# Perceiver layer: block-diagonal keys of four tiles and the rows of ones on ScalarE, first low rows on VectorE, and new orders on all engines

## The chip, the cores and the metric

The kernel runs on one core of one Trainium2 chip. The metric is device time in microseconds. The kernel before takes 262.01 us (median of 3 runs, 261.78 to 262.47).

## The reference

Input x is 32 x 64 x 128, so 16 tiles of 128 rows (two batches each), which the kernel takes in 8 pairs. Three residual stages follow each other, each behind a layer normalisation:

```python
# 1 causal cross attention, 16 heads of 8; only the first 64 context rows are seen
logits = einsum('bqhd,bkhd->bhqk', qh, kh) / sqrt(8); causal mask; softmax
x = x + (einsum('bhqk,bkhd->bqhd', attn, vh)) @ Wo + bo
# 2 linear attention, 128 features per head
q_p = elu(q @ proj_h) + 1;  k_p = elu(k @ proj_h) + 1
kv = einsum('bhnf,bhnd->bhfd', k_p, v);  attn = (q_p @ kv) / (q_p @ k_sum + 1e-8)
x = x + attn @ W_out.T + b_out
# 3 feed-forward with blockwise FP4 rounding of inputs and weights (blocks of 16)
x = x + fp4_linear(silu(fp4_linear(x, w_gate)) * fp4_linear(x, w_up), w_down)
```

## The kernel before

A helper function per step and per tile t (0 to 15) or pair p (0 to 7) exists for each engine, and each engine runs them in an order written out as a list at the end of its section; semaphores tie the engines together. Names begin with x (cross attention), l (linear attention), f (feed-forward) or q (FP4 rounding: qx of the input, qh of the hidden rows). What one engine finds ahead in its list it must finish first, so the lists set everything.

Cross attention of a pair: normalise (GpSimd `x_norm`), transpose (`x_inT`), project queries and keys (`x_q`, `x_k`), spread the keys into a block-diagonal tile `kblk` in which each head's keys keep their own 8 rows and are zero elsewhere (GpSimd `x_kblk`, two products of 128x512 per tile; the first by VectorE), scores (`x_scores`, L564), maximum and subtraction on VectorE, exponential on ScalarE (L879), transpose (`x_probT`), output product (`x_o`, L590), its scaling (`x_on`), transpose (`x_onT`, ScalarE's copy `xonT` L890), output projection and sum. The six tiles 0 to 5 run ahead of everything else, in the head of the program.

Linear attention of a pair: normalise (`ln`), transpose, project queries and keys (`l_qk`) and copy them out of the bank FA twice, as `high` (rounded to the matmul format, L902) and `full` (L903); GpSimd subtracts to `low` (L409). SyncE copies rows of `high` twice and of `low` once into the stacked operand `st`, four groups g of 32 rows, 12 copies in a pair (`l_place`). Rows 0 to 31 of `st` hold ones and are written once. Ten feature products per pair (`l_feature(p, c)`, L647 and L652) multiply `st` with the stacked projection `pst`, which `p_high` (ScalarE, L971) and `p_stack` (VectorE, L1269) make from it; each is followed by ScalarE's exponential (`ebuf`, L921) and VectorE's minimum and maximum (`kp`, `qp`, L1107). `l_kvT`, `l_kv`, `l_oT`, `l_o`, `l_an`, `l_anT`, `l_out` finish the stage.

Feed-forward of a tile: `f_gate` and `f_up` (L727, L737), `f_tanh`, `f_silu`, `f_h`, FP4 rounding over VectorE and GpSimd (`q_scales`, `q_divide`, `q_exponent`, `q_round`), transpose `f_hqT` (L747), `f_down` (L752) and `f_out`. The last pair's input (`own_round(7, "qx")`, tile `fy`) and the last tile's hidden rows (`own_round(15, "qh")`, tile `hy`) are rounded by VectorE alone. The weights are rounded once in the head (`w_divide`, `w_exponent` on VectorE, `w_round`, `w_back` on GpSimd, L456 to L462). Idle products (`busy_first`, `busy_last`, L771) stand where TensorE would wait.

A PSUM bank is handed on by `take(bank, event, value)`: the next writer of FA, LA, XA, XS or LF waits until the last reader is done. The feed-forward steps and `l_qk` share FA.

## Time and profile before

| | |
|---|---|
| median of 3 runs | 262.01 us |
| profiled execution, whole time | 265.29 us |
| its span (first to last instruction) | 263.5 us |
| TensorE busy | 242.4 us (92%) |
| VectorE busy | 216.4 us (82%) |
| ScalarE busy | 181.4 us (69%) |
| GpSimd busy | 201.4 us (76%) |
| mean granted TensorE clock | 0.987 of full |

### The profile page before, as it was taken

The numbers are of one execution on the slowest core, as the hardware profiler recorded it, in microseconds if no ns is written. First come the engines' busy times: TensorE is split into PE (matmuls) and PEld (weight loads), VectorE is DVE, ScalarE is ACT, GpSimd is POOL, SyncE is SP. The second block draws the span as 40 slices with busy tenths as digits, with TensorE's granted clock in tenths as the row PEclk, the third lists the DMA queues.
The fourth block names the chain that finished last, engine by engine and source line by source line (L and its number), as shares of the span: only waits on it lengthen the run. The fifth ranks groups of instructions, "written<-read, shape, count | busy, mean of one in ns | idle before, by whom it ended". The sixth has DMA issues, their size and how long they took to land.

```text
span 263.5 us, 8600 instructions
## 1 busy us (share of the span) xinstructions
PE 242.4 (92%) x3224; PEld 175.0 (66%) x3224; DVE 216.4 (82%) x437; ACT 181.4 (69%) x316; POOL 201.4 (76%) x307
## 2 busy tenths in 40 slices
PE   7869797889999999999999999999999999987876
PEld 3436576775788777869787778887668577534435
DVE  5896848877799599889889899887899999689690
ACT  2263558697999858998888689877888876431201
POOL 5958879969938568878679968987893886995850
PEclk9999979999999999999999999999999999999997
DMA  7910004004002201300410013103204100000001
GB/s 228 399 74 2 2 22 101 2 12 96 16 2 63 62 2 44 83 2 20 102 24 2 2 34 89 25 2 71 52 22 95 49 4 0 22 0 0 22 1 41
DMA packets 8569, 12.50 MB, mean 47 GB/s; under 512 B 1872, under 2 KB 4816, under 8 KB 8400
## 3 DMA queue, kind: packets, MB, share of 16 engines
q1 hardware_dynamic: 8240, 11.62, 16.2%
q8 instruction: 26, 0.43, 0.7%
q10 hardware_dynamic: 288, 0.33, 0.5%
q14 instruction: 15, 0.12, 0.2%
HBM read 4.60 MB, written 1.05 MB: 21 GB/s over the span
## 4 chain that ended last, share of the span: by engine, by line
PE 53%; POOL 18%; DVE 13%; issue 13%; ACT 1%; DMA 1%; POOLq 0%; DVEq 0%; ACTq 0%
PE LA L681 5%; PE LF L647 4%; PE LF L652 4%; PE LA L663 4%; PE XA L590 4%; PE XS L577 3%; PE FA L752 3%; PE FA L737 2%; PE LA L693 2%; PE XS L564 2%; POOL fh L415 2%; POOL kblk L383 2%; PE FA L727 2%; POOL wy L458 2%; PE FA L747 2%
## 5 line engine op out<-in xcount | busy, mean ns | idle before, releaser
L921 ACT ACTIVATE ebuf<-LF 128x1024 f32<-128x1024 f32 (+1 forms) x74 | 61.8, 843 | 9.9 <-PE LF L652 5.6
L1107 DVE SCALAR_TENSOR_TENSOR kp<-ebuf,LF 128x1024 f32<-128x1024 f32 (+1 forms) x38 | 36.9, 983 | 4.1 <-ACT ebuf L921 3.8
L1107 DVE SCALAR_TENSOR_TENSOR qp<-ebuf,LF 128x1024 f32<-128x1024 f32 (+1 forms) x36 | 34.4, 968 | 5.3 <-ACT ebuf L921 4.5
L383 POOL TENSOR_TENSOR kblk<-kT,con 128x512 f32<-128x512 f32 x31 | 32.1, 1062 | 0.2 <-ACT kT L863 0.2
L647 PE MATMUL LF<-pst,st 128*128 128x512 f32 x60 | 25.2, 484 | 1.0 <-DVE pst L1269 0.9
L652 PE MATMUL LF<-st,pst 128*128 128x256 f32 x112 | 23.1, 318 | 1.1 <-DVE qp L1107 0.9
L771 PE MATMUL LF<-idle 128*128 128x512 bf16 x77 | 22.3, 408 | 1.0 <-POOL idle L465 1.0
L652 PEld LDWEIGHTS LF<-st,pst 128*128 128x128 f32 x112 | 16.1, 189 | 7.6 <-issue 6.3
L415 POOL TENSOR_TENSOR fh<-fh,fu 128x352 f32<-128x352 f32 x14 | 13.3, 950 | 6.8 <-DVE fh L1241 6.7
L590 PEld LDWEIGHTS XA<-vb,probT 128*64 128x64 f32 x512 | 15.6, 138 | 3.9 <-issue 2.5
L879 ACT ACTIVATE prob<-prob 128x512 f32<-128x512 f32 (+1 forms) x16 | 13.5, 843 | 6.8 <-DVE prob L1072 6.6
L681 PE MATMUL LA<-qp,kv 128*32 128x128 f32 x512 | 17.3, 275 | 0.5 <-issue 0.3
L663 PE MATMUL LA<-kp,va 128*32 128x128 f32 x512 | 17.3, 276 | 0.0
L1066 DVE TENSOR_REDUCE xmax<-XS 128x16 f32<-128x512 f32 (+1 forms) x13 | 11.6, 889 | 6.7 <-PE XS L564 6.5
L435 POOL TENSOR_TENSOR hy<-hy,he 128x352 f32<-128x352 f32 x15 | 14.2, 950 | 3.6 <-DVE he L1171 3.5
L590 PE MATMUL XA<-vb,probT 128*64 128x18 f32 x512 | 16.4, 212 | 0.6 <-DVE xall L1092 0.4
L681 PEld LDWEIGHTS LA<-qp,kv 128*32 128x32 f32 x512 | 13.1, 109 | 5.3 <-issue 4.6
L663 PEld LDWEIGHTS LA<-kp,va 128*32 128x32 f32 x512 | 13.1, 109 | 3.2 <-issue 2.2
L965 ACT ACTIVATE hqT<-FA 128x384 f32<-128x384 f32 x14 | 7.0, 498 | 11.8 <-PE FA L747 11.8
L440 POOL TENSOR_TENSOR hy<-hy,he 128x352 f32<-128x352 f32 x15 | 14.1, 937 | 1.2
L885 ACT ACTIVATE probT<-XS 128x1024 f32<-128x1024 f32 x13 | 13.3, 1026 | 2.0 <-PE XS L577 1.8
L409 POOL TENSOR_TENSOR low<-full,high 128x512 fp32r<-128x512 f32 x8 | 10.2, 1280 | 5.7 <-ACT full L903 5.7
(208 smaller groups left out, 664.2 us busy)
## 6 DMA issues: line engine op xcount, KB each, us to landing
st<-high SPq DMA_DIRECT2D x64, 64.0 KB, 2.0
st<-low SPq DMA_DIRECT2D x32, 64.0 KB, 2.0
kp<-in_stacked SPq DMA_DIRECT2D x1, 1024.0 KB, 9.3
out<-xall SPq DMA_DIRECT2D x7, 128.0 KB, 2.0
xall<-in_x SPq DMA_DIRECT2D x1, 768.0 KB, 5.6
cT<-in_ctxT SPq DMA_DIRECT2D x1, 768.0 KB, 7.2
wcat<-in_ffn SPq DMA_DIRECT2D x1, 576.0 KB, 11.6
ws<-in_w SPq DMA_DIRECT2D x1, 384.0 KB, 3.9
```

The source lines that it names most:

```text
L383: pool.tensor_tensor(*own_keys(p, s, b), ALU.mult).then_inc(sem["x_kblk"], 1)
L415: pool.tensor_tensor(fh[:, t % 2, :], fh[:, t % 2, :], fu[:, t % 2, :], ALU.mult).then_inc(sem["f_h"], 1)
L435: pool.tensor_tensor(y, y, e, ALU.add).then_inc(sem[q + "_t"], 1)
L440: pool.tensor_tensor(y, y, e, ALU.subtract).then_inc(sem[q + "_q"], 1)
L590: last = pe.matmul(XA[half[b], at:at + 2 * EXTRA], probT[:, hp, j, :, :].rearrange("p s q -> p (s q)"), vb[:, p % 2, 2 * s + b, hp, :], st ...
L647: last = pe.matmul(bank, st[:, p % 2, g, 2 * P + P * s:3 * P + P * s], pst[:, g, :, :], start=True, stop=True)
L652: last = pe.matmul(bank[:, 2 * P * i:2 * P * i + 2 * P], pst[:, h // CH, h % CH, :], st[:, p % 2, h // CH, 0:2 * P], start=True, stop=True)
L663: last = pe.matmul(l_bank(t)[32 * j:32 * j + 32, P * a:P * a + P], va[:, p % 2, s, h, :], kp[:, s, h, :], start=True, stop=True)
L681: last = pe.matmul(l_bank(t)[32 * j:32 * j + 32, P * a:P * a + P], kv[:, s, h, :], qp[:, h, cols(s)], start=True, stop=True)
L771: pe.matmul(bank, idle[:, :], idle[:, 0:1].to_broadcast([P, 512]), start=True, stop=True)
L921: act.activation(e, banks, ACT.Exp, scale=1.0 / E).then_inc(sem["l_e"], 1)
L1107: dve.scalar_tensor_tensor(out=dst[:, 512 * units[0]:512 * units[0] + 512 * len(units)], in0=e, scalar=E, in1=banks, op0=ALU.min, op1=ALU. ...
```

## The change

Five edits and new lists.

- Pairs 1 and 2 (tiles 2 to 5, `SCALED`): no `kT` copy and no GpSimd products. ScalarE's `x_kscaled(p)` writes `kblk` straight from the bank, head by head: 8 instructions of 128x256, each with the head's mask as per-partition scale and the masked bias as per-partition bias (eight more columns of the first weight array).
- The ones in `st`: a ScalarE copy of 32x4096 with scale 0 and bias 1 instead of a VectorE memset.
- Pair 0's `low`: VectorE subtracts straight from the bank FA (`l_low_first`); `full` of pair 0 isn't written.
- SyncE copies `high` of groups 0 and 1 first, then `low` of both; all stores of the output stand behind the last `l_place`, and the store of tile 14 stands ahead of those of pairs 5 and 6.
- The lists of all engines are new, with 34 instead of 26 idle products ahead of the features and 46 instead of 51 behind them. `f_gate` of a tile now stands ahead of its `f_up`.

The counters of `kT` and `kblk` are recounted for the pairs that still use them (`plain`, `spread`).

```diff
-W1, W2 = 3 * D + 2, 6 * D
+W1, W2 = 3 * D + 2 + HP, 6 * D
...
+SCALED = (1, 2)
...
+        bk_heads = ws1[:, 3 * D + 2:3 * D + 2 + HP]
...
+        def plain(n):
+
+            return sum(p not in SCALED for p in range(n))
+
+        def spread(n):
+
+            return sum(0 if t // 2 in SCALED else 2 for t in range(n)) - 1
...
-                    own = slice(32 * g, 32 * g + 32)
                     for c in (1, 2):
                         sp.dma_start(st[32 * c:32 * c + 32, p % 2, g, :].bitcast(F32),
-                                     high[own, :].bitcast(F32)).then_inc(sem[f"l_g{g}"], 16)
-                    if g == 0:
-                        sp.wait_ge(sem["l_low"], p + 1)
-                    sp.dma_start(st[96:128, p % 2, g, :].bitcast(F32),
-                                 low[own, :].bitcast(F32)).then_inc(sem[f"l_g{g}"], 16)
+                                     high[32 * g:32 * g + 32, :].bitcast(F32)).then_inc(sem[f"l_g{g}"], 16)
+                    if g == 1:
+                        if p == 0:
+                            sp.wait_ge(sem["l_low_first"], 1)
+                        else:
+                            sp.wait_ge(sem["l_low"], p)
+                    for n in (() if g == 0 else (0, 1) if g == 1 else (g,)):
+                        sp.dma_start(st[96:128, p % 2, n, :].bitcast(F32),
+                                     low[32 * n:32 * n + 32, :].bitcast(F32)).then_inc(sem[f"l_g{n}"], 16)
...
+            l_place(0); l_place(1); l_place(2); l_place(3); l_place(4); l_place(5); l_place(6); l_place(7)
+            f_store(0); f_store(1); f_store(2); f_store(3); f_store(4); f_store_last(14); f_store(5); f_store(6)
...
-            x_rstd(0); x_kblk(0); x_kblk(1); x_kblk(2); x_kblk(3); x_rstd(1); x_norm(1); x_rstd(2); x_norm(2)
...
+            x_rstd(0); x_kblk(0); x_kblk(1); x_rstd(1); x_norm(1); x_rstd(2); x_res(0); x_norm(2); x_res(1)
+            l_rstd(0); l_norm(0); w_round(); w_back(); x_kblk(6); x_res(2); x_kblk(7); x_rstd(3); x_norm(3)
...
+                if p in SCALED:
+                    take("FA" if p < EARLY else "XA", "x_kscaled", SCALED.index(p) + 1)
+                else:
+                    take("FA" if p < EARLY else "XA", "x_kT", plain(p + 1))
                 pe.matmul(k_bank(p)[:, 0:2 * P], Wk, cT[:, tiles(p), :, :].rearrange("p t b k -> p (t b k)"),
                           start=True, stop=True).then_inc(sem["x_k_psum"], 1)
 
@@ -549,7 +567,10 @@
                 pe.wait_ge(sem["x_qT"], p + 1)
                 if t == 0:
                     pe.wait_ge(sem["x0_kblk"], 1)
-                pe.wait_ge(sem["x_kblk"], 2 * t + 1)
+                if p in SCALED:
+                    pe.wait_ge(sem["x_kscaled"], SCALED.index(p) + 1)
+                else:
+                    pe.wait_ge(sem["x_kblk"], spread(t + 1))
...
+            def x_kscaled(p):
+                act.wait_ge(sem["x_k_psum"], p + 1)
+                act.wait_ge(sem["k_loaded"], 16)
+                act.wait_ge(sem["w1_loaded"], 16)
+                if p > 1:
+                    act.wait_ge(sem["x_s_psum"], 2 * (p - 1))
+                for h in range(HP):
+                    last = act.activation(kblk[:, p % 2, :, h, :], k_bank(p)[:, 0:2 * P].rearrange("p (j k) -> p j k", j=4),
+                                          ACT.Identity, scale=hm8[:, h:h + 1], bias=bk_heads[:, h:h + 1])
+                last.then_inc(sem["x_kscaled"], 1)
...
-                act.wait_ge(sem["l_low"], p)
+                if p == 1:
+                    act.wait_ge(sem["l_low_first"], 1)
+                elif p > 1:
+                    act.wait_ge(sem["l_low"], p - 1)
                 for g in range(G):
                     act.wait_ge(sem[f"l_g{g}"], 48 * p)
                 act.activation(high[:, :], FA[:, :], ACT.Copy).then_inc(sem["l_high"], 1)
-                act.activation(full[:, :], FA[:, :], ACT.Copy).then_inc(sem["l_full"], 1)
+                if p > 0:
+                    act.activation(full[:, :], FA[:, :], ACT.Copy).then_inc(sem["l_full"], 1)
...
+            def st_ones():
+                act.wait_ge(sem["k_loaded"], 16)
+                act.activation(st[0:32, :, :, :].rearrange("p i g c -> p (i g c)"),
+                               con[0:32, IDENT + P - 1:IDENT + P].to_broadcast([32, 8 * G * P]), ACT.Copy, bias=1.0,
+                               scale=0.0).then_inc(sem["ones_made"], 1)
...
+            x_k(0); x_inT(0); x_v(0); x_q(0); x_kscaled(1); x_exp(0); x_kscaled(2); p_high(); x_inT(1); x_exp(1)
...
+            def l_low_first():
+                dve.wait_ge(sem["l_high"], 1)
+                dve.tensor_tensor(low[:, :], FA[:, :], high[:, :].bitcast(F32), ALU.subtract).then_inc(
+                    sem["l_low_first"], 1)
...
-            def st_ones():
-                dve.memset(st[0:32, :, :, :].bitcast(F32), 1.0).then_inc(sem["ones_made"], 1)
...
+            x_stats(0); masks(); x_norm_first(); x_stats(1); x_kblk_first(); x_max(0); x_sub(0); x_stats(2)
...
+    w1 = np.concatenate([part("L0_xattn_Wq"), part("L0_xattn_Wk"), by_parity, column("bq"), column("bk"),
+                         np.where(own > 0, column("bk"), np.float32(0))],
```

ScalarE in the head, before: from the exponential of tile 0 (`prob`) on; `kT` are plain keys, `qT` queries, `probT` transposed probabilities, `vb` values, `xonT` the transposed output of a pair.

```order
L879 ACTIVATE prob<-prob 128x16x32
L863 ACTIVATE kT<-XA,ws 128x256
L872 ACTIVATE vb<-LA 64x32x8 x2
L863 ACTIVATE kT<-XA,ws 128x256
L879 ACTIVATE prob<-prob 128x1024
L845 ACTIVATE inT<-XA 128x256
L885 ACTIVATE probT<-XS 128x32x32
L853 ACTIVATE qT<-XA,ws 128x256
L885 ACTIVATE probT<-LF 128x32x32
L845 ACTIVATE inT<-XA 128x256
L890 ACTIVATE xonT<-XA 128x256
```

ScalarE in the head, after; `kblk` are the block-diagonal keys of pairs 1 and 2 (the eight of pair 1 stand just ahead of this piece), `qp<-kp,con` is the high part of the projection, and `st<-con` the ones.

```order
L913 ACTIVATE prob<-prob 128x16x32
L895 ACTIVATE kblk<-XA,ws,con 128x4x64 x8
L1016 ACTIVATE qp<-kp,con 128x2048
L868 ACTIVATE inT<-XA 128x256
L913 ACTIVATE prob<-prob 128x1024
L876 ACTIVATE qT<-XA,ws 128x256
L919 ACTIVATE probT<-XS 128x32x32
L919 ACTIVATE probT<-LF 128x32x32
L906 ACTIVATE vb<-LA 64x32x8 x2
L1008 ACTIVATE st<-con 32x4096
L906 ACTIVATE vb<-XA 64x32x8 x2
```

Two `kT` rows went, sixteen `kblk` rows came, the high part moved up from behind the first `high` copy, and the ones stand between two `vb`; `xonT` of pair 0 follows two rows later.

TensorE at the last feature products (those that read `st` and `pst`), before; `LA` rows belong to linear attention, `FA` rows to the feed-forward part.

```order
L652 MATMUL LF<-st,pst 128x256 x4
L747 MATMUL FA<-con,hy 128x128 x3
L663 MATMUL LA<-kp,va 32x128 x16
L652 MATMUL XS<-st,pst 128x256 x4
L671 MATMUL LA<-con,kvT 128x128 x4
L752 MATMUL FA<-dwT,hqT 128x128 x6
L681 MATMUL LA<-qp,kv 32x128 x16
L727 MATMUL FA<-fwT,fxT 128x352
L681 MATMUL LA<-qp,kv 32x128 x16
L771 MATMUL LF<-idle 128x512 x3
L693 MATMUL LA<-con,loT 64x36 x16
```

TensorE at the same place, after.

```order
L676 MATMUL LF<-st,pst 128x256 x4
L676 MATMUL XS<-st,pst 128x256 x4
L776 MATMUL FA<-dwT,hqT 128x128 x6
L687 MATMUL LA<-kp,va 32x128 x16
L771 MATMUL FA<-con,hy 128x128 x3
L695 MATMUL LA<-con,kvT 128x128 x4
L771 MATMUL FA<-con,hy 128x128 x3
L742 MATMUL FA<-con,fy 128x128 x2
L705 MATMUL LA<-qp,kv 32x128 x16
L751 MATMUL FA<-fwT,fxT 128x352
L705 MATMUL LA<-qp,kv 32x128 x16
L761 MATMUL FA<-fwT,fxT 128x352
```

Ahead of the last feature product (`XS<-st,pst`) now stand the gates and ups of tile 11; behind it come the down product (`FA<-dwT,hqT`) and the transposes (`FA<-con,hy`) that stood ahead of it, and between the two `LA<-qp,kv` and the `LA<-con,loT` stand gate and up of tile 12 instead of idle products.

TensorE's last rows, before.

```order
L771 MATMUL LF<-idle 128x512 x12
L747 MATMUL FA<-con,hy 128x128 x3
L747 MATMUL XA<-con,hy 128x128 x3
L771 MATMUL LF<-idle 128x512
L752 MATMUL FA<-dwT,hqT 128x128 x3
L752 MATMUL XA<-dwT,hqT 128x128 x3
```

TensorE's last rows, after.

```order
L795 MATMUL LF<-idle 128x512 x13
L771 MATMUL FA<-con,hy 128x128 x3
L795 MATMUL LF<-idle 128x512 x2
L776 MATMUL FA<-dwT,hqT 128x128 x3
L771 MATMUL XA<-con,hy 128x128 x3
L795 MATMUL LF<-idle 128x512 x2
L776 MATMUL XA<-dwT,hqT 128x128 x3
```

Tile 14's down product (`FA<-dwT,hqT`) stands ahead of the transpose of tile 15 (`XA<-con,hy`) instead of behind it.

## Rows read from the trace of the kernel before

**Rows 1.** Stretches: time, busy by engine (instructions), granted clock, DMA share, GB/s.

```profile
core 0: us, PE busy (x) PEld busy (x) DVE busy (x) ACT busy (x) POOL busy (x), PEclk, DMA share, GB/s
44.50:66.70 22.20, 20.36 (x297) 15.05 (x297) 16.81 (x35) 17.59 (x35) 19.66 (x30) 1.00 0.19 44
66.70:88.50 21.80, 21.60 (x337) 17.64 (x334) 18.31 (x33) 20.78 (x35) 16.52 (x26) 1.00 0.15 33
...
200.00:223.00 23.00, 21.83 (x283) 16.07 (x281) 21.54 (x42) 18.70 (x31) 16.23 (x25) 1.00 0.14 34
```

**Rows 2.** Chain of waits, 85 to 130 us, shares by line.

```profile
by line: PE LF L652 10.2%; PE LA L681 9.1%; PE LF L647 8.7%; PE LA L663 6.7%; PE XS L577 6.1%; PE XS L564 5.7%; PE FA L737 5.7%; PE LA L693 4.5%; PE XA L590 4.4%; PE LA L671 3.9%; PE FA L727 3.2%; PE FA L752 3.0%; PE XA L541 2.7%; PE FA L62
```

**Rows 3.** Chain of waits, head: start, us, what.

```profile
31.10 0.94 POOL ln L348
...
39.77 2.61 POOL wy L456
...
42.45 4.58 POOL wy L458
...
49.22 2.06 POOL kblk L383 x2
```

**Rows 4.** Timeline, first 50 us: start, length, engine, line, tiles, idle before.

```profile
9.83 3.47 DVE L1274 MEMSET st<- 32x4096 f32 x1 [0.80 <-issue]
...
13.23 0.62 DVE L1066 TENSOR_REDUCE xmax<-XS 128x16 f32<-128x512 f32 x1
...
25.80 0.38 ACT L890 ACTIVATE xonT<-XA 128x256 f32<-128x256 f32 x1 [3.79 <-PE XA L599]
...
35.78 0.60 ACT L902 ACTIVATE high<-FA 128x512 fp32r<-128x512 f32 x1 [0.68 <-PE FA L624]
...
41.33 3.19 DVE L1269 SCALAR_TENSOR_TENSOR pst<-kp,qp 128x2048 fp32r<-128x2048 f32 x1
...
44.58 0.73 PE L647 MATMUL LF<-pst,st 128*128 128x512 f32 x2 [0.87 <-DVE pst L1269]
...
46.43 2.05 PE L590 MATMUL XA<-vb,probT 128*64 128x18 f32 x64 [0.45 <-DVE xall L1092]
```

**Rows 5.** One stretch of the head, columns as in rows 1.

```profile
30.00:35.00 5.00, 3.36 (x15) 2.78 (x15) 2.58 (x3) 2.50 (x4) 5.00 (x5) 0.76 0.00 2
```

**Rows 6.** ScalarE groups by form, first 60 us: busy us, mean ns.

```profile
L921 ACT ACTIVATE ebuf<-LF 128x1024 f32<-128x1024 f32 x5 | 5.1, 1025 | 2.5 <-PE LF L647 2.3
...
L971 ACT ACTIVATE qp<-kp,con 128x2048 fp32r<-128x2048 f32 x1 | 2.0, 1990 | 0.0
...
L845 ACT ACTIVATE inT<-XA 128x256 f32<-128x256 f32 x4 | 1.5, 380 | 1.8 <-PE XA L514 1.8
L863 ACT ACTIVATE kT<-XA,ws 128x256 f32<-128x256 f32 x3 | 1.4, 472 | 0.1
...
L903 ACT ACTIVATE full<-FA 128x512 f32<-128x512 f32 x2 | 1.2, 598 | 0.0
```

**Rows 7.** Timeline of the tail, last feature product to last output.

```profile
221.71 1.22 DVE L1107 SCALAR_TENSOR_TENSOR qp<-prob,XS 128x1024 f32<-128x1024 f32 x1 [0.15 <-ACT prob L921]
...
232.61 0.23 POOL L335 TENSOR_SCALAR frs<-fmv 128x2 f32<-128x2 f32 x1
...
239.59 0.42 DVE L1211 TENSOR_TENSOR fy<-fy,fsc 128x256 f32<-128x256 f32 x1
...
243.95 0.83 PE L727 MATMUL FA<-fwT,fxT 128*128 128x352 f32 x2 [0.44 <-DVE xall L1252]
...
245.31 0.52 DVE L1241 SCALAR_TENSOR_TENSOR fh<-fth,FA 128x352 f32<-128x352 f32 x1 [1.51 <-ACT fth L954]
...
256.08 0.53 DVE L1211 TENSOR_TENSOR hy<-hy,hsc 128x352 f32<-128x352 f32 x1
...
259.69 1.49 PE L752 MATMUL XA<-dwT,hqT 128*128 128x128 f32 x6
...
261.21 0.29 DVE L1258 TENSOR_TENSOR xall<-XA,xall 128x128 f32<-128x128 f32 x1 [0.99 <-PE XA L752]
```

290 lines of the change are left out of this document (143 added, 147 removed).

## The prediction

> **What bounds the kernel now.** I read three views in this order: the busy times by stretch, then the chain of waits, then the timeline at both ends. In the stretches [rows 1] the reader sees that from 66.7 us on a round of ten feature products (one pair of tiles) takes about 22 us and TensorE is busy for nearly all of it (21.60 of 21.80 us), while VectorE and ScalarE have one to three microseconds of slack each. The chain from 85 to 130 us [rows 2] names TensorE lines and almost nothing else. So between about 67 and 205 us only TensorE work counts, and an edit elsewhere is worth something only if it lets TensorE start its full stretch earlier or shortens what follows it. The first round, 44.5 to 66.7 us, has 1.84 us of idle TensorE (22.20 less 20.36), and the last round before the end, 200 to 223 us, has VectorE at 21.54 of 23.00 us: there two engines bind together [rows 1].
>
> The head is different. From 29 us to 64 us the chain is GpSimd's: normalisation, the rounding of the weights (2.61 and 4.58 us) and the block-diagonal keys, 1.03 us each [rows 3]. TensorE idles beside it and its granted clock falls to 0.76 in 30 to 35 us, after a stretch in which it waited [rows 5]. The first feature product starts at 44.58 us, and the output product of pair 2 (L590) stands behind it, at 46.43 us, and takes 2.05 us [rows 4]. The tail, 222.93 us (end of the last feature product on VectorE) to 263.5 us, is a latency chain over all engines [rows 7].
>
> The profiled execution took 265.29 us for a span of 263.5 us, and the median of the timed runs is 262.01 us. I work out a difference on the profiled timeline and take it off the median.
>
> **The change, part by part: the head.** Keys of tiles 2 to 5. Removed are 8 GpSimd products of 1.03 us, 8.2 us [rows 3], and two ScalarE copies of kT of 0.47 us [rows 6]. Added are 16 ScalarE instructions of 128x256. The nearest rows are 0.380 us for a plain 128x256 read of a bank and 0.472 us for one with a column of biases [rows 6]. The new ones have a column of biases and a column of scales. I take 0.47 us each from the nearest row, since successive ones overlap a little: 7.5 us. The ends are 0.38 (6.1 us in all) and 0.472 plus once more the 0.092 us between the two rows, 0.564 (9.0 us).
>
> The Trainium skill, "ScalarE: Activation LUTs", section "What ACT_TABLE_LOAD costs", says that each per-partition pointer operand adds about 93 ns, and that back-to-back instructions overlap by about as much. The two rows differ by 92 ns, so the trace agrees for one such operand; by that rule the second operand and the overlap cancel and an estimate is also about 7.5 us. It speaks against the change, for 16 small instructions pay the fixed part 16 times.
>
> Ones. VectorE's memset of 32x4096 at 9.83 us takes 3.47 us, and the first maximum waits for it until 13.23 us [rows 4]. It goes. ScalarE gets a 4096-element instruction: from 512 (0.598) to 1024 elements (1.025) a row costs 0.83 ns per element, so from 1.99 us at 2048 [rows 6] I reach 3.7 us; ends 3.47 (what VectorE needed) and twice 1.99.
>
> First low rows. GpSimd's 1.28 us subtraction and one ScalarE copy of 0.598 us [rows 6] go; VectorE does one of about 0.7 us behind the output of pair 1.
>
> ScalarE's sum is 7.5 + 3.7 - 0.94 - 0.60 = +9.7 us, in a head where it had been waiting most of the time. What is queued behind them decides. Laying the new ScalarE order out from the end of the first query copy (9.85 us in the old layout), with 8 x 0.47, one exponential, 8 x 0.47, the 1.99 us high part, three small ones, two 1.02 us probability copies, a value copy, the ones and another value copy, the transposed output xonT of pair 0 begins at about 29.9 us against 25.80 [rows 4]: 4.1 us later. TensorE's transposes and out projection of pair 0 wait for it, and behind them the normalisation on GpSimd. Two things give some back. That normalisation was stretched by a GpSimd pair of instructions at 31.10 us, and the late ones no longer have keys ahead of them; I put l_norm(0) 2.7 us later. But the new TensorE order also asks for tiles 4 and 5 ahead of the first query/key projection, so `high` comes at about 39.6 instead of 35.78 us [rows 4]. The low rows then follow the output of pair 1, the first copies into `st` end near 46 us, and TensorE puts L590 of pair 2 (2.05 us) ahead of the first feature product, which I place at 48.1 us. With the 2.05 us of work already done the like-for-like time before is 44.58 + 2.05 = 46.63, so the head ends 1.5 us late.
>
> Weights. GpSimd has 9.5 us less to do before them, and `p_stack` moves away from them. Before, the 4.58 us instruction at 42.45 us ran beside the 3.19 us one on VectorE at 41.33 [rows 3, 4], while its twin of the same size took 2.61. The Trainium skill, "SBUF — State Buffer", section "SBUF: two separate sides", says a VectorE instruction with two SBUF inputs and a GpSimd one that reads SBUF exclude each other for a whole instruction; by that rule the 4.58 falls to 2.6, and the trace's pair agrees. The rounding should end near 42 us instead of 49.2 us, where two keys begin [rows 3]. This takes away waits of the first round: of its 1.84 us of idle TensorE I count 1.0 us. The head's net loss is 0.5 us.
>
> **The middle.** The two orders do the same TensorE work by the first product of round 1 up to one piece each way, and in later rounds the new one holds f_down back and brings gates and ups forward. By the last feature product the new order leaves for later f_down(3) (1.5 us), two transposes (0.5 each) and one kvT (1.08), and has one gate (0.8) more: 2.8 us less, so TensorE issues it 0.5 - 2.8 = 2.3 us earlier. VectorE, however, has to do f_silu(11) and the scales and exponents of qx 6 before it, some 2.3 us in the fullest stretch [rows 1], and f_out(3), which waits for f_down(3) behind the last product on TensorE. From TensorE's issue to VectorE's end it took 2.3 us before; with f_down(3) and f_out(3) between it takes 1.6 more, and with the 2.3 us not hidden at all 3.9 more. I take 2.3, nearer the lower end since two thirds of that work are small pieces beside waits, and the end of the last feature product stays at 222.93 us.
>
> **The tail**, by five marks [rows 7]. To the last variance on GpSimd (232.61): the new order puts gate and up of tile 12 and f_down(4) ahead of the transpose of pair 7, and a q_exponent and q_scales ahead of VectorE's part: +1.8. From there to the end of fy (240.01): one more f_out and one silu ahead, +0.4. From fy to the silu of tile 14 (245.31): before, the gate could start at 243.95 only when f_down(5) and its output had freed the bank; now both are done first, so the gate follows in about 1.1 us and VectorE has one scales/exponent pair to do: -2.3. From there to the end of the last hy (256.61): the same chain with f_out(6) now inside it, +0.1. From hy to the last output (261.50): tile 14's transpose and down product no longer stand ahead of tile 15's, whose down product began at 259.69: -1.6. Sum -1.6 us. The stores moved on SyncE wait for outputs that are ready; a store costs SyncE some 0.4 us and two stand ahead of the last, all in the 3 us between the outputs of 14 and 15, so I cost them at nothing (at most 0.8 if that gap closes).
>
> Forecast: 262.01 + 0 - 1.6 = 260.4 us.
>
> **Rivals.**
> (B) It cancels. VectorE, at 94% in 200 to 223 us [rows 1], takes the 2.3 us of pulled-forward work one for one beside f_out(3): the tail then starts 1.6 us later and ends where it did: 262.0. For it speaks the full stretch, against it the slack of 10 to 15% that VectorE has in the earlier rounds.
> (C) ScalarE becomes the bound of the head, slower. The 4.1 us by which xonT(0) is late come through whole, with nothing back in the first round: 4.1 instead of 0.5 us, 260.4 + 3.6 = 264.0. It decides once the first feature product starts later than about 49.5 us. For it: +9.7 us on one in-order queue, and a clock that falls when TensorE waits (0.76 [rows 5]). Against it: in the old head GpSimd, which is relieved, was last at nearly each step [rows 3].
> (D) GpSimd's relief counts in full: the 1.84 us of the first round all come back (0.84 more), and VectorE hides the pulled-forward work (1.6 instead of 2.3), so the last feature product ends 1.5 us earlier: 258.9. For it: the chain of the old head is GpSimd's [rows 3]; against it: from 67 us on GpSimd isn't on the chain at all [rows 2].
>
> **How the numbers follow.** Forecast 0.42, B 0.15, C 0.25, D 0.18. A difference of 0.3%, 0.8 us, is about what can be told from none. Faster is the forecast and D, 0.60; same is B, 0.15; slower is C, 0.25. The likeliest case has its own range of 259.3 to 261.2; the range for 8 in 10 goes down past D by the lower price of the key instructions (16 x 0.09 = 1.4 us) and 0.1 us in each of seven rounds, to 256.8, and up past C by their higher price split with the waits, to 264.5.
>
> **What would show it.** The 16 key instructions at about 0.47 us apart and the ones at 3.7 us; xonT(0) near 30 us; the first feature product near 48 us, after L590 of pair 2; the last rounding product ending near 42 us; the last feature product on VectorE ending near 223 us; gate 14 about a microsecond behind fy; the last output about 38.9 us after the last feature product plus the store. The forecast is wrong if rounds in the middle take other than 22 us each (the new order then makes TensorE wait where nothing did), or if the first feature product comes after 49.5 or before 46 us.

## The result: 1.2% slower, and the profile after

| | before | changed |
|---|---|---|
| median, 4 runs each on one chip | 262.24 us (261.78 to 263.2) | 266.5 us (264.94 to 267.37) |
| ratio, 95% interval | | 1.0124 [1.0073, 1.0175] |
| again, beside later kernels | 263.42 us (25 runs) | 266.5 us (4 runs), 1.0122 [1.0047, 1.0197] |
| profiled execution, span | 265.29, 263.5 us | 267.13, 265.1 us |

The forecast was 260.4 us, the range ended at 264.5: the change went the other way. The profiled executions are only 1.84 us apart, since that of before was 3.0 us above its median. Medians of the kernel before move by up to 1.7 us between the groups of runs taken together, so below only ratios to the kernel before in the same group are compared.

The marks of the two traces (us; a pair starts with its first exponential of features; the marks of all kernels below were read in the same way):

| | before | changed |
|---|---|---|
| transposed output `xonT` of pair 0 | 25.80 | 29.46 |
| `high` of pair 0 | 35.78 | 41.36 |
| pair 0, pair 1 start | 45.3, 67.5 | 50.3, 71.5 |
| last feature product ends | 222.9 | 228.9 |
| last `frs`, end of `fy`, end of last `hy` | 232.6, 240.0, 256.6 | 239.0, 246.4, 260.6 |
| last output ends | 261.5 | 263.1 |

From the start of pair 1 to the end the changed kernel needs 191.6 us, before 194.0. So in these two traces the whole loss lies ahead of 71.5 us. The timeline of the changed kernel's head (start, length, engine, line, idle before), lines that answer to [rows 4]:

```profile
10.24 0.69 DVE L1111 TENSOR_REDUCE xmax<-XS 128x16 f32<-128x512 f32 x1 [1.82 <-PE XS L585]
...
17.24 0.47 PE L529 MATMUL XA<-con,xn 128*128 128x128 f32 x2 [2.20 <-ACT kblk L895]
...
24.33 3.62 ACT L1008 ACTIVATE st<-con 32x4096 fp32r<-32x4096 f32 x1
...
29.46 0.38 ACT L924 ACTIVATE xonT<-XA 128x256 f32<-128x256 f32 x1
...
31.92 1.33 DVE L1277 TENSOR_TENSOR wy<-wcat,wsc 128x1152 f32<-128x1152 f32 x1
...
32.09 1.23 POOL L350 TENSOR_SCALAR lrs<-lmv 128x2 f32<-128x2 f32 x1 [1.02 <-DVE lmv L1072]
33.29 0.80 POOL L351 TENSOR_TENSOR lrs<-lmv,con 128x2 f32<-128x2 f32 x1
34.17 1.23 POOL L357 TENSOR_TENSOR lrs<-lrs,con 128x2 f32<-128x2 f32 x1
...
36.51 0.44 PE L636 MATMUL FA<-con,ln 128*128 128x128 f32 x2 [2.21 <-POOL ln L363]
...
37.64 1.68 PE L585 MATMUL LF<-kblk,qT 64*32 64x512 f32 x16
...
41.36 0.60 ACT L939 ACTIVATE high<-FA 128x512 fp32r<-128x512 f32 x1 [3.99 <-PE FA L648]
...
49.55 0.73 PE L671 MATMUL LF<-pst,st 128*128 128x512 f32 x2
```

The maximum comes 3 us earlier, but `xonT` 3.7 us later; what of that is the keys and the ones is tried below. Then two things follow that I had not laid out. The three small GpSimd steps of `l_rstd(0)`, 1.14 us of work, take 3.26 us beside VectorE's `w_divide` and `w_exponent` (L1277 to L1285). And TensorE has two waits of 2.2 us, and in the stretches of both its granted clock is below 1.00 (columns as in [rows 1]; the clock is the third number from the right, and a value between 0.50 and 1.00 is a mean over time at either level):

```profile
15.00:20.00 5.00, 2.80 (x13) 2.23 (x13) 3.33 (x5) 5.00 (x8) 0.00 (x0) 0.75 0.00 0
20.00:25.00 5.00, 4.21 (x82) 3.22 (x80) 2.00 (x2) 3.85 (x7) 0.00 (x0) 0.91 0.00 0
...
35.00:40.00 5.00, 3.49 (x52) 1.52 (x53) 1.98 (x3) 0.68 (x2) 4.75 (x5) 0.79 0.01 3
40.00:45.00 5.00, 5.00 (x93) 4.00 (x92) 3.44 (x7) 2.67 (x4) 4.92 (x4) 0.86 0.16 39
...
49.50:70.70 21.20, 18.63 (x215) 13.21 (x211) 17.32 (x34) 17.47 (x33) 13.71 (x28) 1.00 0.15 36
```

GpSimd, relieved of the keys, does nothing at all from 15 to 25 us. The last line is the first round: TensorE has 2.57 us of idle time in it, against 1.84 us before [rows 1].

### The profile page after: what moved, and what is told of

It is laid out like the page before. It is cut to its first block, busy times and chain, and to the rows that moved or that the text cites. A ratio compares the mean times of both kernels' runs of the same rounds, so it can differ in the third digit from the quotient of the medians.

```text
span 265.1 us, 8602 instructions
## 1 busy us (share of the span) xinstructions
PE 242.6 (92%) x3221; PEld 174.6 (66%) x3227; DVE 211.2 (80%) x437; ACT 191.4 (72%) x330; POOL 189.7 (72%) x298
## 4 chain that ended last, share of the span: by engine, by line
PE 54%; POOL 13%; ACT 10%; DVE 9%; issue 9%; DMA 3%; SPq 1%; POOLq 0%; DVEq 0%; ACTq 0%
PE LA L705 5%; PE XA L611 4%; PE LF L671 4%; PE LA L687 4%; PE LF L676 4%; PE XS L598 3%; PE LA L717 3%; PE FA L761 2%; PE XS L585 2%; PE FA L776 2%; PE FA L751 2%; POOL hy L455 2%; POOL hy L450 2%; PE LA L695 2%; ACT kblk L895 2%
## 5 line engine op out<-in xcount | busy, mean ns | idle before, releaser
L398 POOL TENSOR_TENSOR kblk<-kT,con 128x512 f32<-128x512 f32 x23 | 24.0, 1069 | 0.7 <-DVE xn L1091 0.7
L671 PE MATMUL LF<-pst,st 128*128 128x512 f32 x60 | 23.5, 462 | 0.8 <-DMA st<-low 0.6
L676 PE MATMUL LF<-st,pst 128*128 128x256 f32 x112 | 23.5, 320 | 0.7 <-DVE qp L1157 0.3
L795 PE MATMUL LF<-idle 128*128 128x512 bf16 x74 | 21.2, 412 | 1.3 <-POOL idle L480 1.0
L401 POOL TENSOR_TENSOR xres<-xall,brow 128x256 f32<-128x256 f32 x8 | 5.9, 734 | 14.9 <-DVE brow L1314 14.9
L598 PE MATMUL XS<-con,prob 128*128 128x128 f32 x104 | 14.6, 286 | 0.3 <-ACT probT L919 0.3
L439 POOL TENSOR_TENSOR hy<-fh,hsc 128x352 f32<-128x352 f32 x15 | 11.8, 787 | 4.0 <-DVE hsc L1208 3.8
```

Of the source, the lines that this page charges most:

```text
L398: pool.tensor_tensor(*own_keys(p, s, b), ALU.mult).then_inc(sem["x_kblk"], 1)
L598: last = pe.transpose(bank[:, P * hp:P * hp + P], prob[:, t % 2, P * hp:P * hp + P], ident)
L671: last = pe.matmul(bank, st[:, p % 2, g, 2 * P + P * s:3 * P + P * s], pst[:, g, :, :], start=True, stop=True)
L676: last = pe.matmul(bank[:, 2 * P * i:2 * P * i + 2 * P], pst[:, h // CH, h % CH, :], st[:, p % 2, h // CH, 0:2 * P], start=True, stop=True)
L795: pe.matmul(bank, idle[:, :], idle[:, 0:1].to_broadcast([P, 512]), start=True, stop=True)
```

## Experiments

### Which half loses: heads and rests exchanged

h1: the lists of before up to `l_feature(1, 0)`, those of the changed kernel behind it. h2: the reverse.

> The old head (all lists up to the first feature product of round 1, with the old way of keys, ones and low rows) followed by the new lists for the rest. Theory H (the head alone loses): in the two profiles round 1 begins 4.1 us late and the end is 1.6 us late, so the new rest gains 2.5 us; expected 262.2 - 2.5 = 259.7 us, and round 1 beginning at 67.5 us as before. Theory O (the new orders of the middle and tail cost time on their own, hidden in one profile): 263 us or more.

> The new head with its new keys, ones and low rows, followed by the old lists for the rest. Theory H: round 1 begins at 71.5 us and everything behind follows as before, 262.2 + 4.1 = 266.3 us. Theory O: less than half of that, 264 us or below, since the loss would sit in the lists that are undone here.

Measured: h1 1.0051 [1.0008, 1.0094], pair 1 starts at 71.7 us, 191.6 us from there; h2 1.0357 [1.0296, 1.0417], pair 1 at 72.7, then 196.6. So neither is what theory H asked: h1 did not gain, and h2 lost more than twice the 1.5% that its theory gave it. On h1's TensorE list `x_probT(6)` had come to stand ahead of the first product of pair 1, and its profiled run had a low clock:

```profile
45.00:50.00 5.00, 4.56 (x71) 4.14 (x70) 3.54 (x9) 2.14 (x4) 4.92 (x4) 0.65 0.07 16
```

So I tried the seam again, mended (h3) and one pair earlier (h4).

```diff
-l_oT(0); x_probT(6); l_feature(1, 0); x_inT(5); l_inT(2)    # h1
+l_oT(0); l_feature(1, 0); x_inT(5); x_probT(6); l_inT(2)    # h3
```

> The head of the kernel before up to the first product of tile pair 1 and the changed kernel's order behind it, as in h1, but with the seam mended: on TensorE x_probT(6) stands behind l_feature(1, 0) and x_inT(5) instead of ahead of the product, and ScalarE reads in that order. Theory H (all of the loss lies in the head; from the first exponential of pair 1 the new order needs 191.6 us to the last output against 194.0): pair 1 starts near 67.6 us as in the kernel before, the last output ends near 259.5, and the time is 2.0 to 2.5 us under the kernel before, ratio 0.990 to 0.994. Rival S (the 2 us lost in h1 were not the seam but belong to the new rest, which needs what the new head leaves done): pair 1 again starts at 70 us or later and the ratio is 1.003 or more.

> The head of the kernel before up to the first product of pair 0 (GpSimd up to x_kblk(7)), and the changed kernel's order from there: the seam of h1 and h3 put one round earlier, with x_out(1) and x_o(2) behind the first product as in the kernel before. Theory H (the new order behind the first product is worth 2 to 3 us and only its head loses): first exponential at 43.5 to 45.3 us, pair 1 at 65 to 67 us, then 191.6 us, time 2 to 3 us under the kernel before, ratio 0.989 to 0.993. Rival S (what h1 and h3 lost is not the seam's place: the new order needs the state that its own head leaves): pair 2 at 93 us or later, ratio 1.000 or more.

Measured: h3 1.0075 [1.0033, 1.0118], h4 1.0076 [1.0033, 1.012]. In h3 pair 1 starts at 69.3 us but takes 26.0 us (23.8 in the changed kernel); in h4 pair 0 takes 25.8 us (22.2 in the kernel before). Neither confirms H, and both ratios are those of rival S: a list may need the state that its own head leaves (which pieces are done, who holds which bank). Which part of that state it is was not tried. The traces of h1, h3 and h4 say little on it, since all three have a granted clock of 0.65 to 0.67 from 45 to 55 us and of 0.66 already from 15 to 20 us, where their lists are those of before and the trace of before has 1.00. That h3 loses without the clock too is shown by its executions at a clock of 0.999 or 1.0: 263.38 to 265.63 us, against 261.63 to 261.76 of the kernel before at 1.0 in the same group.

For the comparison of the two rests the marks within one trace serve better: 191.5 to 191.7 us in ten traces with the rest of the changed kernel (its own, h1 and eight of the kernels below; e10 has 191.9, h3 and h4 with their seams 194.5 and 192.0), against 194.0, or 192.7 where the old tail ran at full clock (b3).

### One part of the change undone, or done alone

e1: the keys of tiles 2 to 5 back on GpSimd, in its idle stretch. e2: the ones by GpSimd there. e10: the ones by VectorE ahead of `x_max(0)` as before. b1, b2: the kernel before with only the keys, or only the ones, on ScalarE (b3 repeats b2 in more rounds).

```diff
 # e1
-SCALED = (1, 2)
+SCALED = ()
-x_rstd(0); x_kblk(0); x_kblk(1); x_rstd(1); x_norm(1); x_rstd(2); x_res(0)      # GpSimd
+x_rstd(0); x_kblk(0); x_kblk(1); x_kblk(2); x_kblk(3); x_rstd(1); x_norm(1); x_rstd(2); x_kblk(4); x_kblk(5); x_res(0)
 # b2
-x_kblk_first(); st_ones(); x_max(0)      # VectorE
+x_kblk_first(); x_max(0)
-x_inT(2); x_onT(0)                       # ScalarE
+x_inT(2); st_ones(); x_onT(0)
```

> The changed kernel with one part undone: keys of tiles 2 to 5 by GpSimd again, in the stretch of 12 to 29 us in which it stands idle, and two plain copies on ScalarE instead of 16. Theory A (ScalarE is the bound of the head): ScalarE loses 7.55 us and gets 0.94 back, the transposed output of pair 0 comes at 29.46 - 5 us or so, and what follows gains 3 us or more: 263.5 us or below. Rival G (the wait for the bias row, which blocks GpSimd until 28.8 us, and the stretched GpSimd steps behind it set the head): under 1 us gained, 265.5 us or more.

> The changed kernel with the ones written by GpSimd in its idle stretch ahead of the first residual sum. Theory A: the 3.62 us instruction stands straight between the output product of pair 0 and the value copy that its transpose waits for, so all 3.6 us come off the head until the next engine binds: 263.5 us. Rival G: no gain, 266 us.

> The changed kernel with one part undone: the ones again by VectorE's memset ahead of x_max(0), not by ScalarE. Theory A (in the changed head ScalarE is on the path, and 3.62 us less on it show): the first maximum waits to 13.2 us or later, but the first output transpose comes within 0.5 us of 29.46 or up to 2 us earlier, and the two groups of executions (a start at the lower level or not) fall together, as the memset covers the difference; ratio 1.005 to 1.010. Rival B (the early maximum is what carries the new head): xonT(0) 2 us or more later, ratio 1.016 or more.

> The kernel before with one part of the change: x_kscaled(1) and x_kscaled(2) on ScalarE (16 key instructions, 7.5 us, in place of two copies of 0.5 us) and x_kblk(2) to x_kblk(5) off GpSimd, in the old order. Theory K (in the head ScalarE is on the path and each key instruction ahead of the first output shows): the first output transpose xonT(0) comes 2 to 4 us later than 25.8 us and the time rises by 1 to 3 us, ratio 1.004 to 1.011. Rival G (GpSimd was the bound and its 8.2 us of relief outweigh it): xonT(0) within 1 us of 25.8 and the first product up to 1.5 us earlier, ratio 0.995 to 1.000.

> The kernel before with one part of the change alone: the ones by ScalarE behind x_inT(2), where it waited 3.79 us for the first output transpose, and no memset on VectorE. Theory A (VectorE's 3.47 us ahead of the first maximum lay on the path): the first maximum at 11 us instead of 13.23, xonT(0) 1 to 2.3 us earlier than 25.8, the time 1 to 2 us under the kernel before, ratio 0.992 to 0.997. Rival C (the old head is held elsewhere, and TensorE's earlier work ends in new waits, with a lower clock behind them or the start at the lower level coming through): ratio 0.999 to 1.008.

| kernel | ratio, 95% interval | xonT(0) | pair 1 starts |
|---|---|---|---|
| e1 keys back on GpSimd | 1.0056 [1.0013, 1.0098] | 27.98 | 69.6 |
| e2 ones on GpSimd | 1.011 [1.004, 1.018] | 31.40 | 72.2 |
| e10 ones back on VectorE | 1.0176 [1.0135, 1.0217] | 31.34 | 72.3 |
| b1 keys alone | 1.0355 [1.0277, 1.0432] | 36.63 | 76.9 |
| b2 ones alone | 0.9966 [0.9932, 1.0] | 24.20 | 64.5 |
| b3 = b2 again | 0.9969 [0.9934, 1.0005] | 24.04 | 64.3 |

The two parts have opposite signs. The ones on ScalarE gain about 0.3% alone (both intervals end at no change, so the size is weakly known). The changed kernel without them on ScalarE (e10) is 0.5% slower still, though the intervals overlap; its four executions lie within 0.7 us of each other, as theory A had it for the spread, but the ratio is rival B's. In b2 the instruction fills a wait that ScalarE had anyway (3.79 us, [rows 4]; 0.31 us is left of it):

```profile
10.81 0.69 DVE L1072 TENSOR_REDUCE xmax<-XS 128x16 f32<-128x512 f32 x1 [3.47 <-PE XS L564]
...
20.29 3.60 ACT L969 ACTIVATE st<-con 32x4096 fp32r<-32x4096 f32 x1
24.20 0.38 ACT L890 ACTIVATE xonT<-XA 128x256 f32<-128x256 f32 x1 [0.31 <-PE XA L599]
```

e2 gained nothing clear: ScalarE then waits 3.28 us for `x_v(2)` where the ones had stood, so they cost next to nothing at their place. Its later marks are those of a late start (below); the changed kernel in a late start has `xonT` at 31.73 us (a0). The keys lose in either order. Taken off ScalarE (e1), `xonT` comes 1.5 us sooner, not the 5 of theory A, pair 1 starts 1.9 us sooner, and the ratio falls by 0.7%, more than rival G allowed. So the keys are less than half of the 3.7 us by which `xonT` was late.

A third part was never tried alone: the new order of the head. e1 and b2 both have the keys on GpSimd and the ones on ScalarE and differ by the new lists and the first low rows, and e1's `xonT` is 3.8 us and its pair 1 5.1 us later than b2's. The next section takes back some of that.

In b1, where the 16 instructions stand at the place of the copies, `x_kscaled(1)` is ahead of the first query copy, which comes at 14.35 instead of 9.57 us; TensorE starves and its clock is at the lower level in whole stretches, where the same key product takes 1.22 instead of 0.60 us. The loss, 3.6%, is over three times the most that theory K had. The stretches of b1 (columns as above) and a wait in it:

```profile
10.00:15.00 5.00, 1.34 (x14) 0.59 (x15) 1.81 (x1) 4.82 (x12) 0.46 (x1) 0.86 0.88 357
15.00:20.00 5.00, 5.00 (x65) 2.17 (x66) 2.35 (x7) 0.63 (x1) 1.22 (x4) 0.50 0.01 3
...
25.00:30.00 5.00, 5.00 (x18) 3.44 (x17) 0.17 (x1) 2.79 (x5) 0.88 (x2) 0.50 0.00 0
```

```profile
24.48 1.22 PE L547 MATMUL XA<-cT,ws 128*128 128x256 f32 x2 [3.41 <-ACT kblk L889]
```

### The norm beside VectorE's large steps, and the clock behind the waits

```diff
 # e6, VectorE
-w_scales(); p_stack(); x_max(2); ...; l_stats(0); w_divide(); w_exponent(); x_max(4)
+w_scales(); p_stack(); w_divide(); w_exponent(); x_max(2); ...; l_stats(0); x_max(4)
 # c1, TensorE
-busy_first(9); x_inT(1); ...; x_k(3); l_inT(0)
+busy_first(16); x_inT(1); ...; x_k(3); busy_first(6); l_inT(0)
```

> The changed kernel with w_divide and w_exponent (2.85 us of VectorE over shared data) moved from behind l_stats(0) to behind p_stack, where VectorE waited 2.39 us. Theory N (GpSimd's three tiny steps of l_rstd(0) took 3.26 us instead of 1.13 because VectorE's three large steps ran beside them): they take 1.1 us again, ln is ready 1.5 to 2 us earlier, pair 1 starts 1.5 us earlier and the time falls by 1.5 us to a ratio of about 1.005 to 1.007. Rival C (TensorE's queue and not the norm bounds the stage up to the first product): the steps shrink, but pair 1 starts within 0.5 us of where it did and the ratio stays at 1.010 to 1.014.

> The changed kernel with idle products of TensorE added where its queue waited: 16 instead of 9 ahead of x_inT(1) (the wait there was 2.20 us, 7 more take about 2.1 us at the low level) and 6 ahead of l_inT(0) (the wait there was 2.21 us). Nothing else changes. Theory C: the clock no longer falls behind these waits, the score products of tiles 4 and 5 take 0.6 and 1.05 us instead of 0.61 and 1.68, the first exponential of pair 0 comes 1 to 1.5 us earlier, and the time is 1 to 1.5 us under the changed kernel. Rival F (the waits are data's and the clock follows something else): marks within 0.4 us of the changed kernel's, time the same; the added products may even cost 0.3 us where they overrun.

> The changed kernel itself, unedited, beside the next three on the same chip, for the clock and span of each of its executions. Theory C (part of the loss is TensorE's granted clock: the waits in the new head are followed by stretches at the lower level in nearly every execution, where the kernel before has executions without any): mean clock 0.987 to 0.994 in nearly all executions, none or few at 1.0, ratio 1.010 to 1.015. Rival: executions at 1.0 are as frequent as in the kernel before, and they are as far behind its executions at 1.0 as the medians are.

| kernel | ratio, 95% interval | high(0) | pair 1 | executions at clock 1.0 |
|---|---|---|---|---|
| a0 the changed kernel again | 1.0122 [1.0047, 1.0197] | 42.06 | 73.0 | 0 of 4 |
| e6 round early | 1.0026 [0.9988, 1.0065] | 37.39 | 67.1 | 1 of 10 |
| c1 more idle products | 1.0053 [1.0021, 1.0085] | 38.93 | 68.8 | 8 of 10 |

Both theories hold, and e6 gave more than I had asked of it; the kernel before had 10 of 25 executions at clock 1.0 beside a0. Moving two VectorE steps that nobody on the path waits for took 1.0 of the 1.2% back. In e6 the same three GpSimd steps, the score products and `high`:

```profile
31.82 0.23 POOL L350 TENSOR_SCALAR lrs<-lmv 128x2 f32<-128x2 f32 x1 [1.08 <-DVE lmv L1072]
32.01 0.20 POOL L351 TENSOR_TENSOR lrs<-lmv,con 128x2 f32<-128x2 f32 x1
32.29 0.71 POOL L357 TENSOR_TENSOR lrs<-lrs,con 128x2 f32<-128x2 f32 x1
...
35.24 1.05 PE L585 MATMUL LF<-kblk,qT 64*32 64x512 f32 x16
...
37.39 0.60 ACT L939 ACTIVATE high<-FA 128x512 fp32r<-128x512 f32 x1 [2.15 <-PE FA L648]
```

The steps are 2.1 us shorter (3.26 to 1.14), and with them goes TensorE's wait of 2.21 us and the low clock that followed it, another 1.5 us: from `xonT` to the first exponential it is 20.9 us in the changed kernel, 17.2 in e6. So with the keys and ones still on ScalarE and `xonT` 3.3 us later than in the kernel before, e6 starts pair 0 only 1.0 us later and pair 1 0.4 us earlier than it. c1 shows the clock by itself: filled with idle products the waits leave no low stretch, and the same score products are

```profile
36.78 1.05 PE L585 MATMUL LF<-kblk,qT 64*32 64x512 f32 x16
```

instead of 1.68 us. Nothing else was changed in c1, and its time fell by 0.7%. The low clock does not follow such a wait in every execution: in a0 the stretches behind the second wait are at 1.00 and those behind the first at 0.67, in h2 it is the other way about (1.00 behind the first, 0.66 behind the second). The wait of 2.21 us, less the fill, was still 0.90: idle products cost nothing where the queue waits anyway.

The Trainium skill, "SBUF — State Buffer", section "SBUF: two separate sides", says that a VectorE instruction with two inputs in SBUF and a GpSimd one that reads SBUF hold a shared port for a whole instruction and block each other. The trace agrees for `w_divide` (two inputs): `lrs` L350, begun beside it, took 1.23 us instead of 0.23. That the two steps behind it were stretched beside `w_exponent`, whose instructions have one SBUF input each, is in the rows too (0.80 and 1.23 instead of 0.20 and 0.71).

The same collision stood in the trace of before, where I had not looked at the lengths: `l_norm(0)` beside `w_divide`, 2.18 us where its kind takes 0.88.

```profile
29.44 1.35 DVE L1227 TENSOR_TENSOR wy<-wcat,wsc 128x1152 f32<-128x1152 f32 x1
...
29.86 2.18 POOL L348 TENSOR_SCALAR ln<-xall,lrs 128x128 f32<-128x128 f32 x2 [0.18 <-POOL lrs L342]
```

### Mending several places, and two kinds of start

```diff
 # e7: e1, e6, on VectorE l_feature(0, 0) ahead of x_ro(2); x_on(2), and on TensorE
-l_inT(0); x_scores(4); x_scores(5); l_qk(0); ...; busy_first(2); x_o(2); l_feature(0, 0)
+l_inT(0); l_qk(0); x_scores(4); x_scores(5); ...; busy_first(2); l_feature(0, 0); x_o(2)
 # e8: e6, x_res(0) behind x_norm(2), busy_first(16) ahead of x_inT(1)
 # e9: e8, busy_first(6) ahead of l_inT(0), and
-busy_first(8); x_v(0); x_k(0)
+busy_first(10); x_v(0); x_k(0)
```

> The changed kernel with four places of the head mended at once: the 16 key instructions of ScalarE back on GpSimd in its 14.9 us of idle time, w_divide and w_exponent behind p_stack, l_qk(0) ahead of the two score steps on TensorE, and x_o(2) with its two VectorE steps behind the first product of pair 0. Theory A (the loss is the sum of these places in the head's order): the first exponential of pair 0 at 45 to 46 us instead of 50.3, that of pair 1 at 67 to 68 instead of 71.5, time 3.5 to 4.5 us under the changed kernel, ratio 0.995 to 1.000. Rival D (the head is bound by data and TensorE's granted clock, and what is moved forward waits elsewhere): pair 1 starts at 69.5 or later, as with the keys alone, and the ratio is 1.005 or more.

> e6 (w_divide and w_exponent behind p_stack) with two additions: 7 more idle products ahead of x_inT(1), and x_res(0) behind x_norm(2) on GpSimd. Theory: e6 has left one wait of 2.18 us, with a granted clock of 0.84 and 0.82 behind it from 15 to 25 us; with that gone the first output transpose comes 0.5 to 1 us earlier than e6's 29.13 us and the time is 262.0 to 262.5 on this scale, ratio 0.998 to 1.001. Rival: xonT(0) is set by ScalarE, whose queue was busy there anyway (16 key instructions, the stack, the ones), and nothing moves: ratio 1.002 to 1.004 as in e6.

> e8 with 6 more idle products ahead of l_inT(0) (as in c1) and 10 instead of 8 ahead of the first product of all. Theory W (e8's executions fall into two groups 2 us apart, as TensorE's rows before about 10 us take twice as long in one group: a start at the lower level; two more idle products bring the higher level in time): nearly all executions in the lower group, clock 1.0, median 262.0 to 262.4, ratio 0.994 to 0.998. Rival (the number of idle products at the start does not decide it): both groups again, a third or more of the executions at 264 or above, ratio 0.997 to 1.002.

e7 failed, 1.0237 [1.0166, 1.0309]: rival D's ratio, with pair 1 at 71.5 us. With the keys ahead of the norm on GpSimd, VectorE waited 3.53 us for a small GpSimd step of the norm, and the stack `pst` ended at 24.19 us (21.31 in the changed kernel). So `w_divide` and `w_exponent` behind it now stood ahead of the maximum that carried the path: `xonT` at 31.15 us instead of e1's 27.98. VectorE was at 4.79 of 5 us while TensorE had 1.48:

```profile
25.00:30.00 5.00, 1.48 (x18) 1.32 (x19) 4.79 (x8) 1.44 (x3) 0.00 (x0) 0.88 0.00 0
```

Two edits that help apart did harm together with two more; their marks must be laid out anew, not added. Which of the four does what was not taken apart.

e8: 0.9986 [0.9942, 1.0031]. Its spans form two groups, 260.0 to 260.5 us (6 executions) and 262.0 to 263.3 (4). The profiled one is of the second, and shows why; TensorE's first rows in e8 and in the changed kernel's profiled execution:

```profile
5.01 1.12 PE L559 MATMUL LA<-ws,cT 128*64 128x64 f32 x16 [0.44 <-DMA cT<-in_ctxT]
6.07 1.22 PE L551 MATMUL FA<-cT,ws 128*128 128x256 f32 x2
7.08 2.34 PE L795 MATMUL LF<-idle 128*128 128x512 bf16 x5
```

```profile
4.92 0.69 PE L559 MATMUL LA<-ws,cT 128*64 128x64 f32 x16 [0.66 <-DMA cT<-in_ctxT]
5.54 0.70 PE L551 MATMUL FA<-cT,ws 128*128 128x256 f32 x2
6.07 1.25 PE L795 MATMUL LF<-idle 128*128 128x512 bf16 x5
```

The same instructions take nearly twice as long up to about 10 us, the lengths that they have at the lower of TensorE's two levels, and the first maximum comes at 12.55 instead of 10.24 us. The granted clock reads 1.00 in both, so only the lengths tell. Of the profiled executions with the changed head, a0, e2, e8 and e10 started so; that of the changed kernel, e1, e6, e7, c1, e9 and h2 did not. a0 is the changed kernel itself, so its two traces give the price: the first maximum and `xonT` are 2.3 us later in a0, the last output 1.4 us (the two also differ in where their clock is low). A late start is no property of the new order (b1 started so too). In the kernel before, VectorE's memset, which ends at 13.23 us [rows 4], would cover it: that is my reading, and only e10's equal times speak for it. Against it, the kernel before also has two groups at clock 1.0 beside a0, 260.99 to 262.02 us (6 executions) and 263.33 to 263.77 us (4). e9, with two more idle products at the start (they end at 5.09 us, the data come at 5.12), has 12 executions of 262.45 to 263.57 us, one group, all at clock 0.999 or 1.0; ratio 0.9978 [0.9954, 1.0003], the upper edge of theory W. One other edit went with them, so that the two products alone did it is likely, not shown.

The Trainium skill, "TensorE: Matmul & The Clock Gate", section "Part 1: The HAM clock gate (the "warmup" mystery)", says that the number of slow matmuls at a kernel's start varies from run to run of one kernel. The two traces of the changed kernel agree (five idle products in 1.25 or 2.34 us).

### Towards a better kernel

g1 put b2 together with the early rounding steps and more idle products on the order of before (b3 ran beside it).

```diff
 # g1: b2, 9 instead of 8 and 5 instead of 2 idle products at two places, x_kblk(5) behind x_res(0) on GpSimd, and on VectorE
-w_scales(); x_max(2); x_sub(2); o_bias(); x_stats(3); x_ro(0); x_on(0); x_max(3); ...; x_sub(3); w_divide(); w_exponent()
+w_scales(); w_divide(); w_exponent(); x_max(2); x_sub(2); o_bias(); x_ro(0); x_on(0); x_max(3); x_stats(3); ...; x_sub(3)
```

> A candidate that puts together what the runs found, on the order of the kernel before: the ones by ScalarE (b2), w_divide and w_exponent behind w_scales instead of beside l_norm(0) (which took 2.17 us there instead of 0.88), 9 instead of 8 idle products at the start and 5 instead of 2 ahead of x_inT(1). Theory (the same collision costs the kernel before 1.3 us): l_norm(0) takes 0.88 us, the first product comes 1 us earlier than in b2 unless the stack pst holds it, time 1 to 3 us under the kernel before, ratio 0.988 to 0.996. Rival (the first product of b2 waited 1.07 us for pst and not for the norm's chain): the norm is shorter and nothing follows, ratio 0.996 to 1.000.

> b2 again, the kernel before with only the ones by ScalarE, in more rounds: its interval reached from 0.9932 to 1.0000. Theory A: ratio 0.993 to 0.998 with the interval under 1. Rival: the gain was the spread of the executions, ratio 0.999 or more.

g1: 0.9978 [0.9945, 1.0012], the rival's. The norm is short again (0.88 us), but now VectorE's steps run beside GpSimd's keys, and it is they that stretch (1.33 and 0.76 us in e6):

```profile
19.56 2.14 DVE L1234 TENSOR_TENSOR wy<-wcat,wsc 128x1152 f32<-128x1152 f32 x1
21.73 1.49 DVE L1239 TENSOR_SCALAR we<-wy 128x1152 uint32<-128x1152 uint32 x1
```

They stand ahead of the maximum of tile 2, `xonT` comes at 26.86 instead of 24.04 us (part of it from a first normalisation that was itself 1 us later), and the first product waits 1.07 us for `pst` as in b2. The best is b2 with its one edit: about 0.3% under the kernel before in both measurements (b2, b3), each with an interval that ends at no change.

## Why the prediction was wrong

**The head's net, the step that failed.** Predicted: pair 1 starts 0.5 us late. Measured between the traces: 4.0 us late. The prices of the new instructions were right: 3.75 us for 8 key instructions (0.47 each) and 3.62 us for the ones (3.7), and `xonT` was 3.7 us late (29.46; forecast 29.9). What failed is what was to give it back, in two places.

The first is the step from `xonT` to `high`: forecast 9.7 us (29.9 to 39.6), measured 11.9 (29.46 to 41.36), and so the first feature product came at 49.55 us (forecast 48.1). I put l_norm(0) 2.7 us late: it started at 35.58, 5.7 us later than before (29.86). I counted the relief that GpSimd gets and did not ask what VectorE does beside it, though I named that very exclusion for the 4.58 us instruction of the weights. I also misread a row: the GpSimd entry at 31.10 us [rows 3], which I took for a pair that stretched the norm, is the second half of the norm itself, and what ran beside the norm was VectorE's `w_divide` and `w_exponent`. And I left the clock at its value. e6 and c1 show the two terms, 2.1 us and about 1.5 us. The kernel before paid a part of both (its norm was 1.3 us too long, its clock at 0.76 [rows 5]), which is why the step grew by only 1.9 us between the traces.

The second is the first round. The forecast took 3.05 us off it: the 2.05 us of L590, done ahead of it, and 1.0 us of idle time that GpSimd's relief would end. It became 0.9 us shorter (21.2 against 22.2 us). TensorE's work fell by 1.7 us (20.36 to 18.63), but its idle time rose from 1.84 to 2.57 us instead of falling. The waits in it are 1.0 us for a value copy of ScalarE and 0.6 us for a transfer of low rows, and none is for GpSimd. The rounding on GpSimd was nearly as forecast: its instruction of 4.58 us took 2.61, and it ended at 43.98 us (forecast 42). So it came forward and the round gained nothing by it.

**Rival C** was nearest, 264.0 us at 0.25: its point of decision, a first product later than about 49.5 us, was passed by 0.05 us. Its number had xonT's 4.1 us coming through whole with nothing back in the first round, and pair 1 was 4.0 us late, so the size fits; the mechanism was only partly its own. It named ScalarE's queue as the bound. Of xonT's 3.7 us the keys are 1.5 (e1), and e6 recovers 1.0% with ScalarE's queue untouched. So what let it come through was in large part GpSimd's stretched steps and the low clock. That its point of decision was met so closely is luck.

**The middle.** Predicted: from the start of pair 1 the last feature product ends 0.5 us sooner than before, TensorE issuing it 2.8 us earlier and VectorE's pulled-forward work taking 2.3. Measured: 1.9 us later (157.3 against 155.4). The VectorE term came out at the lower end of its range: from the last exponential to the end of the product it is 3.8 against 2.3 us, +1.5. The TensorE term failed: the last exponential came 153.5 us after pair 1 against 153.2, not 2.8 us sooner. By the start of pair 7 the changed kernel was 0.7 us ahead (136.2 against 136.9); in the last round it lost 1.1. Nor do rounds take 22 us each, as the prediction's last test has it: before they took 22.5, 24.2, 23.3, 27.1, 21.5 and 18.4 us from pair 1 to pair 7, changed 23.8, 24.5, 23.3, 23.5, 23.7 and 17.4. In the last 25 us to its product TensorE idles 2.31 us and VectorE 1.29; in the last of [rows 1], 23 us, it was 1.17 and 1.46:

```profile
204.00:229.00 25.00, 22.69 (x287) 16.67 (x286) 23.71 (x50) 19.48 (x33) 22.78 (x36) 1.00 0.04 12
```

**The tail.** Predicted 1.6 us shorter from the last feature product to the end, measured 4.3 (38.6 to 34.3). By its marks: to `frs` +0.5 (forecast +1.8), to the end of fy -0.1 (+0.4), from there to the end of hy -2.3 (-2.3 and +0.1), from hy to the last output -2.4 (-1.6). So the new bank order at fy was right, and the rest better than forecast. But 1.3 us of the last term is no work of the change: the profiled execution of before had a low clock there, and its down products took nearly twice their time [rows 7]. The last ones before, after, and in b3, which has the same tail as before:

```profile
259.69 1.49 PE L752 MATMUL XA<-dwT,hqT 128*128 128x128 f32 x6
```

```profile
261.89 0.91 PE L776 MATMUL XA<-dwT,hqT 128*128 128x128 f32 x6 [0.24 <-ACT hqT L1004]
```

```profile
255.84 0.83 PE L752 MATMUL XA<-dwT,hqT 128*128 128x128 f32 x6
```

In b3 it is 192.7 us from pair 1 to the end. Middle and tail are thus worth 1.1 us undisturbed, not 2.4, where 2.1 was forecast.

**The base of the sum.** I took a difference on the profiled timeline off the median. The executions of before spread over 260.9 to 267.5 us with their clock: 260.94 to 263.77 at clock 1.0, 265.5 to 267.5 at 0.981 or less. The profiled one was 3.0 us above the median of 262.24, with low stretches at 30 to 40 us [rows 5] and from 255 us; the changed kernel's was 0.6 above. That is why the traces differ by 1.8 us and the medians by 4.3. Of these 2.4 us, which the trace of before contains and its usual execution doesn't, 1.3 are the low clock of the tail; the rest is likely the one of the head, not shown.

What stays open: why the last round did not use the work left for later, how much of the clock's part belongs to the two waits at 17 and 36 us each (they were filled together), which piece of the head's new order costs the rest, and what the new order of the middle would give on a head made for it.

## What to carry to other kernels

Where work leaves one engine, look at what the others do at the new times beside the path: two bookkeeping steps that nobody waited for cost 1%, the low clock behind them included, by standing next to three tiny ones that everybody waited for. Fill every wait of TensorE in the head with idle products and compare executions by their clock before a difference of traces is trusted. Try the parts of a bundle one by one, the order too, since here one part gained about 0.3% while its companions lost some 1.5%.
